# Two layer norms in a routed FFN kernel: which engine applies the mean and the scale

### What is the reference?

```python
def layernorm(x):                        # eps = 1e-5
    m, v = mean(x), var(x)               # over the 512 values of a row
    return (x - m) / sqrt(v + eps)

x = x + sum over e of (expert(token) == e) * ((silu(h @ C[e].T) * (h @ C[e].T)) @ C[e])   # h = layernorm(x)
bw = where(W >= 0, 1, -1) * mean(abs(W), row)
x = x + layernorm(x) @ bw.T + bias
```

### What was edited?

VectorE writes both norms with one `tensor_scalar` (subtract the mean, multiply by the scale) in place of ScalarE's `activation`. It also adds eps, as a third column of `mv`. GpSimd is left with the power and, for the first norm, the mask. VectorE's program gets the norms at new places: `norm1` ahead of `stats1` in the loop, `norm2` after `gT_lo`, and new places at the start and at the end.

```diff
-            def power(j, mv, var, rs, s_stats, s_var, s_rs, s_used):
+            def power(j, mv, rs, s_stats, s_rs, s_used):
                 at_least(pool, s_stats, j + 1)
+                at_least(pool, s_used, j)
                 waited(pool)
-                g.tensor_scalar(var[:], mv[:, 1:2], EPS, None, ALU.add).then_inc(s_var, 1)
-                pool.wait_ge(s_var, j + 1)
-                at_least(pool, s_used, j)
-                g.tensor_tensor(rs[:], var[:], minus_half[:], ALU.pow).then_inc(s_rs, 1)
-                pool.wait_ge(s_rs, j + 1)
-                waited(pool)
+                g.tensor_tensor(rs[:], mv[:, 2:3], minus_half[:], ALU.pow).then_inc(s_rs, 1)

             def constants1(j):
...
-                g.tensor_tensor(rs1_in[:], rs1[:], in_item[:, bass.ds(j, 1)], ALU.mult).then_inc(s_rs1_in, 1)
-                pool.wait_ge(s_rs1_in, j + 1)
-                waited(pool)
-                g.tensor_scalar(nm1[:], mv1[:, 0:1], rs1_in[:], -1.0, ALU.mult, ALU.mult).then_inc(s_const1, 1)
+                g.tensor_tensor(rs1_in[:], rs1[:], in_item[:, bass.ds(j, 1)], ALU.mult).then_inc(s_const1, 1)

             def constants2(j):
-                power(j, mv2, var2, rs2, s_stats2, s_var2, s_rs2, s_h2)
-                g.tensor_scalar(nm2[:], mv2[:, 0:1], rs2[:], -1.0, ALU.mult, ALU.mult).then_inc(s_const2, 1)
+                power(j, mv2, rs2, s_stats2, s_const2, s_h2)
...
-            def norm2(j):                       # ScalarE; norm1 in the same way
-                at_least(act, s_const2, j + 1)
-                at_least(act, s_h2T_ps, j)
-                a.activation(h2[:], tile_of(xs, j), ACT.Identity, bias=nm2[:], scale=rs2[:]).then_inc(s_h2, 1)
...
+            def norm2(j):                       # VectorE; norm1 in the same way, with rs1_in
+                at_least(dve, s_const2, j + 1)
+                at_least(dve, s_h2T_ps, j)
+                waited(dve)
+                v.tensor_scalar(h2[:], tile_of(xs, j), mv2[:, 0:1], rs2[:], ALU.subtract, ALU.mult).then_inc(s_h2, 1)
...
             def stats2(j):                      # stats1 in the same way
...
-                at_least(dve, s_const2, j)
+                at_least(dve, s_h2, j)
                 waited(dve)
-                v.bn_aggr(mv2[:], bn2[:]).then_inc(s_stats2, 1)
+                v.bn_aggr(mv2[:, 0:2], bn2[:]).then_inc(s_mv2, 1)
+                dve.wait_ge(s_mv2, j + 1)
+                waited(dve)
+                v.tensor_scalar(mv2[:, 2:3], mv2[:, 1:2], EPS, None, ALU.add).then_inc(s_stats2, 1)
...
             def body(i):                        # VectorE, the loop
...
+                if has(i + 2, NI):
+                    norm1(i + 2, norm_tile)
                 if has(i + 3, NI):
                     stats1(i + 3, next_tile)
                 if has(i - 1, NI):
                     residual(i - 1, prev_tile)
                 if has(i - LAG + 1, NT):
                     stats2(i - LAG + 1)
                 if has(i, NI):
                     rest(gT_lo, ps_gT, gT_hi, s_gT_hi, s_gT_lo, i)
+                if has(i - LAG + 1, NT) and not (fixed(i) and i == LAST_ITEM - 1):
+                    norm2(i - LAG + 1)
...
             gate(LAST_ITEM)                     # VectorE, the end
+            norm2(LAST_TILE - 2)
             scale(LAST_TILE - 3)
             rest(hT_lo, ps_gT, hT_hi, s_gT_hi, s_gT_lo, LAST_ITEM)
             rest(h2T_lo, ps_h2T, h2T_hi, s_h2T_hi, s_h2T_lo, LAST_TILE - 2)
             residual(LAST_ITEM - 1, tile_17)
             stats2(LAST_TILE - 1)
+            norm2(LAST_TILE - 1)
             residual(LAST_ITEM, tile_18, ps_hT)
             stats2(LAST_TILE)
             scale(LAST_TILE - 2)
+            norm2(LAST_TILE)
             rest(h2T_lo, ps_h2T, h2T_hi, s_h2T_hi, s_h2T_lo, LAST_TILE - 1)
```

More of the change, by code:

```diff
@@ L122, in xattn_ffn @@
         bn1, bn2 = sb("bn1", [P, 6]), sb("bn2", [P, 6])
-        mv1, mv2 = sb("mv1", [P, 2]), sb("mv2", [P, 2])
-        var1, var2 = sb("var1", [P, 1]), sb("var2", [P, 1])
+        mv1, mv2 = sb("mv1", [P, 3]), sb("mv2", [P, 3])
         rs1, rs2 = sb("rs1", [P, 1]), sb("rs2", [P, 1])
         rs1_in = sb("rs1_in", [P, 1])
-        nm1, nm2 = sb("nm1", [P, 1]), sb("nm2", [P, 1])
         h, h2 = sb("h", [P, D]), sb("h2", [P, D])
@@ L138, in xattn_ffn @@
         s_bn1, s_stats1 = sem("s_bn1"), sem("s_stats1")
-        s_var1, s_rs1, s_rs1_in = sem("s_var1"), sem("s_rs1"), sem("s_rs1_in")
+        s_mv1, s_mv2, s_rs1 = sem("s_mv1"), sem("s_mv2"), sem("s_rs1")
         s_const1, s_h = sem("s_const1"), sem("s_h")
@@ L146, in xattn_ffn @@
         s_bn2, s_stats2 = sem("s_bn2"), sem("s_stats2")
-        s_var2, s_rs2 = sem("s_var2"), sem("s_rs2")
         s_const2, s_h2 = sem("s_const2"), sem("s_h2")
@@ L272, in gather, with constants1 @@
                     .then_inc(s_rows[j] if j < EARLY else s_rows_rest, 16)
-            def power(j, mv, var, rs, s_stats, s_var, s_rs, s_used):
+            def power(j, mv, rs, s_stats, s_rs, s_used):
                 at_least(pool, s_stats, j + 1)
+                at_least(pool, s_used, j)
                 waited(pool)
-                g.tensor_scalar(var[:], mv[:, 1:2], EPS, None, ALU.add).then_inc(s_var, 1)
-                pool.wait_ge(s_var, j + 1)
-                at_least(pool, s_used, j)
-                g.tensor_tensor(rs[:], var[:], minus_half[:], ALU.pow).then_inc(s_rs, 1)
-                pool.wait_ge(s_rs, j + 1)
-                waited(pool)
-            def constants1(j):
-                power(j, mv1, var1, rs1, s_stats1, s_var1, s_rs1, s_h)
-                g.tensor_tensor(rs1_in[:], rs1[:], in_item[:, bass.ds(j, 1)], ALU.mult).then_inc(s_rs1_in, 1)
-                pool.wait_ge(s_rs1_in, j + 1)
-                waited(pool)
-                g.tensor_scalar(nm1[:], mv1[:, 0:1], rs1_in[:], -1.0, ALU.mult, ALU.mult).then_inc(s_const1, 1)
+                g.tensor_tensor(rs[:], mv[:, 2:3], minus_half[:], ALU.pow).then_inc(s_rs, 1)
+            def constants1(j):
+                power(j, mv1, rs1, s_stats1, s_rs1, s_h)
+                pool.wait_ge(s_rs1, j + 1)
+                waited(pool)
+                g.tensor_tensor(rs1_in[:], rs1[:], in_item[:, bass.ds(j, 1)], ALU.mult).then_inc(s_const1, 1)
             def constants2(j):
-                power(j, mv2, var2, rs2, s_stats2, s_var2, s_rs2, s_h2)
-                g.tensor_scalar(nm2[:], mv2[:, 0:1], rs2[:], -1.0, ALU.mult, ALU.mult).then_inc(s_const2, 1)
+                power(j, mv2, rs2, s_stats2, s_const2, s_h2)
             def add_bias(j):
@@ L382, in prep_hi @@
                     a.activation(ct_hi[:, at:at + D], prep_banks[n][:], ACT.Copy).then_inc(s_prep_hi, 1)
[L384 to L388, removed]
             def make_silu(i):
@@ L424, in body @@
                          .then_inc(s_sign, 1)
-                if has(i + 2, NI):
-                    norm1(i + 2)
                 if has(i, NI):
                     make_gT_hi(i, gT_hi)
-                if has(i - LAG + 1, NT) and not (fixed(i) and i == LAST_ITEM - 1):
-                    norm2(i - LAG + 1)
                 if fixed(i) and i in (1, 2):
@@ L453, in _ @@
             prep_hi(1)
-            act.wait_ge(s_item_tile, 1)
-            norm1(0)
             act.wait_ge(s_hT_ps, 1)
             a.activation(hT_hi[:], ps_hT[:], ACT.Copy).then_inc(s_hT_hi, 1)
-            norm1(1)
             iterate(act, body)
             make_silu(LAST_ITEM)
-            norm2(LAST_TILE - 2)
             make_gT_hi(LAST_ITEM, hT_hi)
             make_h2T_hi(LAST_TILE - 2)
-            norm2(LAST_TILE - 1)
             make_h2T_hi(LAST_TILE - 1)
-            norm2(LAST_TILE)
             act.wait_ge(s_h2T_ps, NT)
@@ L593, in stats1, with norm1 @@
                 dve.wait_ge(s_bn1, j + 1)
-                at_least(dve, s_const1, j)
+                at_least(dve, s_h, j)
                 waited(dve)
-                v.bn_aggr(mv1[:], bn1[:]).then_inc(s_stats1, 1)
+                v.bn_aggr(mv1[:, 0:2], bn1[:]).then_inc(s_mv1, 1)
+                dve.wait_ge(s_mv1, j + 1)
+                waited(dve)
+                v.tensor_scalar(mv1[:, 2:3], mv1[:, 1:2], EPS, None, ALU.add).then_inc(s_stats1, 1)
+            def norm1(j, tile):
+                at_least(dve, s_const1, j + 1)
+                at_least(dve, s_hT_ps, j)
+                waited(dve)
+                v.tensor_scalar(h[:], tile_of(xs, tile), mv1[:, 0:1], rs1_in[:], ALU.subtract, ALU.mult)\
+                 .then_inc(s_h, 1)
+            def norm2(j):
+                at_least(dve, s_const2, j + 1)
+                at_least(dve, s_h2T_ps, j)
+                waited(dve)
+                v.tensor_scalar(h2[:], tile_of(xs, j), mv2[:, 0:1], rs2[:], ALU.subtract, ALU.mult).then_inc(s_h2, 1)
             def rest(lo, ps, hi, s_hi, s_lo, j):
@@ L643, in body @@
                 next_tile = load(dve, item_tile, i + 3, NT - 1) if has(i + 3, NI) else None
+                norm_tile = load(dve, item_tile, i + 2, NT - 1) if has(i + 2, NI) else None
```

(8 more changed lines are left out.)

### What did one profiled run look like?

One profiled execution on the slowest core, in us unless ns is written; L12 is line 12 of the kernel. 1 busy time (PEld: TensorE's weight loads), 2 busy tenths in 40 slices (PEclk: granted clock), 3 DMA queues, 4 the chain that ended last, 5 costly groups with the idle time before them and its releaser, 6 DMA issues.

```text
span 198.9 us, 3852 instructions
## 1 busy us (share of the span) xinstructions
PE 178.1 (90%) x923; PEld 144.4 (73%) x924; DVE 121.1 (61%) x257; ACT 82.6 (42%) x145; POOL 117.4 (59%) x217
## 2 busy tenths in 40 slices
PE   0669999999999989999999999999999999999740
PEld 0567988888888867787878787878778787887430
DVE  4976889663755656565666556464656555555860
ACT  3664576393442536344342424252525334141400
POOL 3766676752062667566667675766757577554650
PEclk9999999999999999999999999999999999999996
DMA  5759983540200010101010100101010101101021
GB/s 146 278 129 350 391 280 120 161 109 0 53 2 3 0 53 3 53 0 53 2 53 0 53 12 40 53 0 53 0 53 0 53 3 54 53 0 56 2 105 53
DMA packets 6173, 14.32 MB, mean 72 GB/s; under 512 B 1296, under 2 KB 1296, under 8 KB 6160
## 3 DMA queue, kind: packets, MB, share of 16 engines
q0 software_dynamic: 2560, 8.39, 12.3%
q1 hardware_dynamic: 3600, 5.78, 8.6%
HBM read 9.97 MB, written 4.20 MB: 71 GB/s over the span
## 4 chain that ended last, share of the span: by engine, by line
POOL 26%; issue 20%; PE 12%; ACT 5%; DVE 4%; POOLq 2%; DVEq 0%; ACTq 0%
POOL rs L281 7%; POOL out_rows L314 6%; POOL out_rows_dram L321 5%; ACT h L408 5%; POOL var L278 3%; POOL nm L296 2%; PE ps_y L760 1%; PE ps_y L758 1%; PE ps_y L759 1%; POOL rs_in L288 1%; PE ps_m L789 1%; PE ps_z L760 1%; PE ps_z L759 1%; PE ps_z L758 1%; PE ps_m L790 1%
## 5 line engine op out<-in xcount | busy, mean ns | idle before, releaser
L408 ACT ACTIVATE h<-xs,nm,rs 128x512 f32<-128x512 f32 (+1 forms) x16 | 13.0, 814 | 51.2 <-POOL nm L296 51.2
L758 PE MATMUL ps_z<-ct_hi,hT_hi 128*128 x76 | 30.6, 402 | 0.0
L760 PE MATMUL ps_z<-ct_hi,hT_lo 128*128 x76 | 30.1, 396 | 0.0
L758 PE MATMUL ps_y<-ct_hi,gT_hi 128*128 x72 | 30.0, 417 | 0.0
L759 PE MATMUL ps_z<-ct_lo,hT_hi 128*128 x76 | 30.0, 394 | 0.0
L388 ACT ACTIVATE h<-xs,nm,rs_in 128x512 f32 x19 | 15.6, 820 | 31.3 <-POOL nm L291 31.2
L760 PE MATMUL ps_y<-ct_hi,gT_lo 128*128 x72 | 28.5, 396 | 0.0
L759 PE MATMUL ps_y<-ct_lo,gT_hi 128*128 x72 | 28.4, 394 | 0.0
L304 POOL TENSOR_TENSOR xs<-xs,bias_bc 128x512 f32 (+1 forms) x14 | 18.1, 1291 | 15.9 <-ACT h L408 14.9
L789 PE MATMUL ps_m<-half_sign,h2T_hi 128*128 128x512 f32 x60 | 25.0, 416 | 1.4 <-DVE h2T_lo L600 1.4
L633 DVE TENSOR_TENSOR gu<-ps_z,silu 128x512 f32<-128x512 f32 x19 | 13.1, 692 | 20.3 <-ACT silu L394 20.3
(11 more groups left out here) (166 smaller groups left out, 347.0 us busy)
## 6 DMA issues: line engine op xcount, KB each, us to landing
nat<-in_ctx_w SPq DMA_DIRECT2D x4, 1024.0 KB, 7.5
nat<-in_weight SPq DMA_DIRECT2D x1, 1024.0 KB, 13.4
xs<-in_x,token_of POOLq DMA_INDIRECT x16, 3.8
bias_bc<-in_bias SPq DMA_DIRECT2D x1, 256.0 KB, 12.7
alpha<-alpha_dram SPq DMA_DIRECT2D x1, 256.0 KB, 3.3
out_rows_dram<-out_rows,out_idx POOLq DMA_INDIRECT x14, 2.8
tid<-in_token_ids SPq DMA_DIRECT2D x1, 8.0 KB, 1.6
alpha_dram<-row_abs SPq DMA_DIRECT2D x1, 2.0 KB, 9.8
```

The lines of the kernel that those rows point to most:

```text
L408: a.activation(h2[:], tile_of(xs, j), ACT.Identity, bias=nm2[:], scale=rs2[:]).then_inc(s_h2, 1)
L758: t.matmul(ps[:], hi[:, blk], c_hi, start=(k == 0), stop=False)
L760: last = t.matmul(ps[:], lo[:, blk], c_hi, start=False, stop=(k == KD - 1))
```

### How long did it take before?

| what | value |
|---|---|
| time, median of 3 runs | 200.65 us (200.48 to 200.79) |
| span of the profiled execution | 198.9 us |
| TensorE busy (matmul) | 178.1 us, 90% |
| VectorE busy | 121.1 us, 61% |
| GpSimd busy | 117.4 us, 59% |
| ScalarE busy | 82.6 us, 42% |
| chain that ended last: GpSimd / issue / TensorE / ScalarE | 26% / 20% / 12% / 5% of the span |
| TensorE waits for `h2` on ScalarE (L408) | 3.4 us in 8 waits, longest 1.0 |

### What did the forecast say?

The prediction took a chain of waits through GpSimd to bound the loop, with TensorE nearly full: 200.65 - 5.6 (rounds) - 0.5 (start) + 1.0 (end) = 195.55, rounded up to 195.8 us, range 193.6 to 198.6.

### Faster or slower?

New time over old: 1.0756, so slower.

The changed kernel takes 215.75 us (215.33 to 216.62) against 200.64 us for the kernel before: a ratio of 1.0756, interval 1.0737 to 1.0776.

A forecast was written before the change was run, and what follows sets the result against it.

The forecast's parts named there:

- VectorE gets about 1.1 us busier per round, which still leaves it below 9: Loop, VectorE: two norms at 0.36 us each plus the eps steps add about 1.1 us, staying below 9 a round.
- Stalls on GpSimd's power ahead of each norm: Loop rival: in-order VectorE stalls, delaying gate and low parts; 0.6 us in twelve rounds, about 203 us; slower 0.09.
- A norm takes 0.36 us: VectorE's one-source operation on 128x512 in SBUF was put at 1.43/4 = 0.36 us, against 0.82 on ScalarE.
- TensorE alone sets the round, near 8.8 us: Loop: the second norm comes over 1 us before TensorE wants it, so TensorE alone sets the round, near 8.8 us.
- The chain through GpSimd: Loop before the change: waits through GpSimd's serial steps and ScalarE's second norm close the 9.26 us round.
- forecast for the rounds: Loop: TensorE's 0.47 us idle before the second norm's transpose goes in some twelve rounds, gaining 5.6 us.
- The end loses 1.0 us: End, VectorE: tile 14's norm delays the last residual some 0.8 us, the last norm precedes a low part; 1.0 lost.
- The start may give 0.5 us: Start, where the first norm is made alone: may gain 0.5 us.

### Why was the prediction wrong?

**The main cause.** The kernel became slower by 15.1 us because VectorE's program was made the round, by the order of things in it and in GpSimd's program and not by the amount of vector work. With all of the vector work kept, moving three register loads off the head of VectorE's round took the time from 215.75 to 207.58 us, and making GpSimd's power for the first norm earlier as well took it to 200.5; the kernel before, measured beside that one, took 200.8. With the loads spread what held the round, at 9.56 us, was a loop of waits over both engines: GpSimd's power for the second norm, that norm, GpSimd's bias addition, GpSimd's power and mask for the first norm, that norm, VectorE's residual and second statistics, and the power again. The move of the first norm, with its register load, is what brought it about: with that norm alone back on ScalarE the kernel took 199.26 us, with the second alone back 213.27, the same loop then holding the round at 10.28 us.

**"VectorE gets about 1.1 us busier per round, which still leaves it below 9": this step failed.** The amount was close: VectorE's busy time a round went from 5.50 to 6.74 us, 1.24 more. But the step compared busy time with the round and left out what an engine's program does between its vector instructions. In a round after the change VectorE is empty for 2.05 us at the head, where it loads three tile numbers into registers, it waits some 0.4 us for GpSimd's power, and about 1.0 us lies in gaps between its own instructions, most of them waits for its own previous result. With the 6.74 that makes 10.22 us a round against 9.32 before. In the kernel before, the same program had a head of 1.42 us and slack in waits for other engines, which is why the head didn't show in the time. The third load came with the change and was not priced at all: without it the head was 1.57 us, the round 9.75, and the time 209.44 us. The Trainium skill, in "DMA: Bandwidth & Descriptors", section "Latency and other measured facts", gives a `tensor_load` a floor of about 600 ns. One register load of three in a row cost 0.48 us here, less than that; no row of the trace times a load by itself.

**"Stalls on GpSimd's power ahead of each norm" was named as the way to the other side, with about 203 us.** The direction was right and the time too small, and the rival would have been right by only a part of the cause: the register loads stood in neither it nor the forecast. In the rounds of the changed kernel that stall is 0.37 to 0.42 us, ahead of the second norm only. With the loads out of the way the stall ahead of the first norm appears as well, 0.39 us, and with it a cost that the prediction didn't have: the first norm takes 1.48 us in place of 0.54, because it begins beside GpSimd's addition and ends 0.28 us after it. The Trainium skill, in "SBUF — State Buffer", section "Who interferes with whom", says that VectorE in a two-port mode and GpSimd share a port pair, and that the second to start waits until the first has finished. The rows agree as to the wait, 1.48 us beside an addition and 0.55 behind one, but they don't bear out the order: in every other round with the loads spread the norm's row begins 0.04 us ahead of the addition's (107.20 against 107.24 us), and it is still the norm that is held, for 1.60 us. No row names the mode that the norm runs in.

**"A norm takes 0.36 us" was too low.** That was the spacing of an operation with constants and a 16-bit output; with its mean and scale read per row and a 32-bit output it takes 0.55 us, and 0.46 from its start to the next.

**"TensorE alone sets the round, near 8.8 us" was right about TensorE, wrong about this kernel.** With the first norm back on ScalarE the round was 8.80 us and TensorE made up 84% of the chain that ended last; with both norms on VectorE, the loads spread and the power early it was 8.78. The chain through GpSimd did bound the kernel before: the first of these two differs from it only in the second norm and that norm's eps, power and bias steps, and its round was 0.53 us shorter. Between the gates of items 5 and 16 it gained 5.6 us on the kernel before, as much as was forecast for the rounds, and the second gained 4.4. Neither total shows all of it, since the stretch from the gate of item 18 to the end took 4.4 and 4.2 us longer. The change as made took GpSimd's bound away and put two others in its place, VectorE's program with its loads and, behind it, the loop over both engines.

**"The end loses 1.0 us": right in kind, mis-sized.** From the gate of item 18 to the end it took 24.3 us before and 27.7 after, 3.4 more. Two parts were seen. The norm of tile 14 did hold the last residual, by an estimated 0.9 us where 0.8 was forecast: it waited 0.97 us for GpSimd's power, and the residual ran at 194.29 us, 1.19 after its product had ended, against 0.25 before. And a low part was queued behind the last norm; putting it ahead of that norm gave back 1.8 us by the medians, 1.0 of it in this stretch of the profiled executions. Unpriced were that this norm met GpSimd's addition and took 1.47 us, and that TensorE, idle for 4.19 us, ran at a granted clock of 0.50 about 1 us after its return, where a product takes 0.63 us instead of 0.39.

**"The start may give 0.5 us": wrong.** Up to the gate of item 0 it took 24.7 us instead of 22.7. The trace shows an empty head of 1.11 us ahead of that gate, and a wait of 0.6 us on TensorE for a low part of the weights that was put behind the first norm. With the loads spread that gate came at 23.45.

What stays open: how much of the 10.22 us round is the two eps steps, which were not taken out by themselves; what the earlier power does while the loads stand at the head, which was not run; and what makes up the remaining 2.4 us at the end.

### What carries over to other kernels?

Before work is moved to an engine that is "61% busy", follow its program through one round from start to start and count the register loads and the waits for its own results with the busy time: that sum, not the busy share, says whether it has room. Put register loads behind long operations, not together at the head of a round. And when two steps of a chain move onto one in-order engine, draw the loop that the waits now close: here, once the loads were spread, it was cut by making the first norm's small GpSimd steps earlier, which was worth 7.1 us, nearly as much as the 8.2 of the loads.

### What did the hardware show that was not expected?

- Three register loads at the head of VectorE's round left the engine empty for 2.05 us; two left 1.57 in the same kernel without the third, and 1.42 in the kernel before. Behind vector operations of 0.6 us each they left 0.3 us at most in one place.
- A `tensor_scalar` of 128x512 in float32 that began within 0.1 us of a GpSimd addition's start, ahead of it or behind it, took 1.47 to 1.61 us and ended some 0.28 us after the addition; one that began 1.1 us or more behind that start took 0.54 or 0.55. So the time depends on some tenths of a microsecond in the order of starts, and shortening VectorE's program by taking out the second norm gained no time in the rounds (10.28 us against 10.22).
- After an idle stretch of 4.19 us TensorE's second product still took 0.39 us, at 199.89 us; between 201 and 203 us the granted clock was 0.50, and a product took 0.63.
